# Landmark queries and keys kept apart: an audio tower on eight cores, its score stage recast in quadrants and its value loads moved

## The chip, the cores and the metric

The kernel runs on the 8 cores of one Trainium2 chip. Each core computes one of the 8 batches and, for the statistics that span all batches and heads, repeats the small parts of the others; nothing is exchanged. The metric is the time on the device, in microseconds, of the slowest core.

## The reference, cut to what matters

Three layers run one behind the other on x, 8 batches of 371 token windows of 115 values each:

1. Tokens: a product with a 115x128 weight, relu, and a normalisation over all batches and tokens.
2. Nystrom attention (8 heads of 64, 64 landmarks) behind a layer norm. With q, k and v the projections, q_l and k_l the means over runs of 6 padded tokens:

```
attn1 = softmax(q k_l^T);  attn2 = softmax(q_l k_l^T);  attn3 = softmax(q_l k^T)
z = attn2^T / (max row sum * max column sum over all batches and heads)
six times: z = 0.25 z (13 I - xz (15 I - xz (7 I - xz))),  xz = attn2 z
out = attn1 z (attn3 v) + convolution of v over 33 taps;  x = x + out w_out + b_out
```

3. A feed-forward layer: the distance of each token to 128 positions gives a softmax of 128 weights, which weigh 128 products of the token with 128x128 value matrices (value_weight, 8.4 MB in float32); the sum goes through one more 128x128 product.

## The kernel before, in words

Everything is written by hand, one instruction list for each engine in program order, joined by named semaphores; no planner reorders it. The 371 tokens and one row of padding ahead stand in 3 tiles of 126 rows.

The stretch that the change touches runs like this on TensorE (the functions are printed below):

- After the token products, `head_products` forms, for each head, the 128x128 product of the query weight with the key weight (and its transpose), 16 products in all; ScalarE keeps them in g_k and g_q (`head_products_kept`, line 752), scaled.
- `landmark_keys(n, p)` (line 398) multiplies g_k with the landmarks of 4 batches; ScalarE and VectorE copy the 8 results into big_a (lines 821 and 1229). So big_a is "key times query weight", 128 long, and `landmark_scores(q, k)` (line 405) takes two batches at a time: all 128 rows of the array by 64 columns, 512 wide, 8 heads in one. The own batch's scores come apart (line 426).
- `own_keys` (line 435) forms b_own from g_q in two halves: four heads ahead of `landmark_scores(2, 0)`, four behind the first product of the pseudo-inverse; GpSimd copies a_own out of big_a.
- VectorE takes maxima of the scores, subtracts them, sums the exponentials and inverts the sums (lines 1234, 1239, 1244, 1251); TensorE sums columns (line 476); the two maxima make the factor with which six iterations of the pseudo-inverse start (line 453 is each product of 8 heads). The other work of the attention fills the gaps of these iterations (`fill`).
- In the sixth iteration VectorE forms the row sums of attn1, `sums1(i)` (lines 1343, 1345), GpSimd multiplies with their inverses (line 1118), TensorE turns the tile (`a1_transposed`, line 516), projects the convolved values (line 505) and forms gw (line 617), ScalarE keeps gw (line 956), and `attention_out` (line 628) follows.
- From there on TensorE runs 96 chunks of the value products, three matmuls of 512 columns each (lines 682 to 684), and ScalarE, VectorE and GpSimd weigh and add them.

GpSimd also issues the value loads: `high_load(k)` (line 1081) brings a megabyte to v_hi, ScalarE and VectorE write its rounded negative to v_lo (lines 841 and 1258), and `low_added(k)` (line 1098) adds the same megabyte to v_lo by an accumulating DMA. All of these go through one DMA queue in order.

Of the kernel before, what the change touches and what calls it, by code (L numbers as in the profile page):

```python
# [22 lines left out]
P = 128  # L23
# [33 lines left out]
ZR = 4  # L57
# [3 lines left out]
FIRST = TILE - LEAD  # L61
DBANK = (2, 3, 6, 7, 0, 1, 2, 3)
# [13 lines left out]
def audio_tower(nc, win_in, pack_a_in, pack_b_in, pack_c_in, pack_d_in, wqkt_in, rows_in, vw, out):  # L76
    with ExitStack() as ctx:
# [57 lines left out]
        LATER = 2 * SUMS * GRP * P + ZR * CHUNK + 3 * TILES * P + 3 * TP  # L135
# [6 lines left out]
        a_own = sb("a_own", [P, HM], at=early)  # L142
        b_own = sb("b_own", [P, HEADS, M], at=early)
# [14 lines left out]
        xhi = sb("xhi", [P, TILES, TILE], F32R)  # L158
        xlo = sb("xlo", [P, TILES, TILE], F32R)
# [14 lines left out]
        wqkt = sb("wqkt", [P, 2 * PAIRS, P], at=first)  # L174
# [10 lines left out]
        g_q = sb("g_q", [P, HEADS, P], at=front)  # L185
        g_k = sb("g_k", [P, HEADS, P], at=front)
        landmarks = sb("landmarks", [P, B, M], at=front)
        big_a = sb("big_a", [P, B, HEADS, M], at=front)

        squares = big_a[:].rearrange("p b h m -> p (b h m)")[:, 0:B * TILES * P].rearrange("p (n c) -> p n c", c=P)  # L190

        z_tok = big_a[:].rearrange("p b h m -> p (b h m)")[:, B * TILES * P:(B + 2) * TILES * P]\
# [16 lines left out]
        R = slice(0, TILE)  # L209

# [40 lines left out]
        def part(i, g):  # L251

            return acc[R, i % 2, g * GRP:(g + 1) * GRP, :]
# [9 lines left out]
        def low_room(eng, c):  # L263
# [4 lines left out]
            if c * CHUNK + CHUNK > FREE_1:  # L268
                eng.wait_ge(s["sim2_mm"], TWOS)
                eng.wait_ge(s["b_mm"], 2)  # L270
                eng.wait_ge(s["a_kept"], 1)
# [26 lines left out]
        def _(pe):  # L298
# [25 lines left out]
            pe.wait_ge(s["relu"], 6)  # L324
            head_products(4, 0, PAIRS)


            pe.wait_ge(s["ld_b"], 16)
# [64 lines left out]
            def landmark_keys(n, p):  # L393
# [16 lines left out]
            pe.wait_ge(s["g_evac"], 4)  # L410
# [14 lines left out]
            for hd in range(HEADS):  # L425
                mm = pe.matmul(bank[1][half(hd), cols(hd // 2, M)], landmarks[:, 0, :], big_a[:, 0, hd, :],
                               start=True, stop=True)
# [5 lines left out]
            def own_keys(hds):  # L433
                for hd in hds:
                    mm = pe.matmul(bank[4][:, cols(hd, M)], g_q[:, hd % 2 * PAIRS + hd // 2, :], landmarks[:, 0, :],
                                   start=True, stop=True)
                mm.then_inc(s["b_mm"], 1)
# [623 lines left out]
        def _(pool):  # L1061
# [21 lines left out]
            for k in range(VLOADS - 2):  # L1083
                high_load(k)
# [514 lines left out]
```

## Time and profile before

| what | us |
|---|---|
| median of the 3 runs shown | 173.61 (157.31, 173.61, 174.68) |
| the profiled execution, whole | 157.6 |
| its span on the slowest core, core 7 | 155.8 |
| spans of the cores | 154.4 to 155.8 |

The profile follows core 7. Its rows give the start of a group and its length, both in us; the length of a group of matmuls holds the flight of the last one.

### The profile page before, as it was taken

How to read it: one execution, taken by the hardware profiler on the slowest of the kernel's cores; microseconds unless marked ns; L12 is line 12 of the kernel's file. 1: busy time of each engine (PE TensorE's matmuls, PEld its weight loads, DVE VectorE, ACT ScalarE, POOL GpSimd, SP SyncE). 2: the span in 40 equal slices, each digit the busy share in tenths (PEclk: the TensorE clock that was granted, in tenths of full speed). 3: DMA queues.
4: the chain of work that ended last, by engine and by line, in shares of the span. 5: the costliest groups of instructions: out<-in, count | busy, mean ns of one | idle time of the engine just before them, and what ended most of it. 6: DMA issues, size and time to landing. Idle time of an engine off the chain costs nothing.

```text
span 155.8 us, 3738 instructions; the slowest of 8 cores (154.4 to 155.8 us)
## 1 busy us (share of the span) xinstructions
PE 147.2 (94%) x1252; PEld 112.2 (72%) x1252; DVE 122.7 (79%) x409; ACT 118.0 (76%) x361; POOL 75.5 (48%) x87
## 2 busy tenths in 40 slices
PE   7778998999999999999799999999999999999992
PEld 3346974766666775998687688887787887777881
DVE  0148998798998966665558899998999898999891
ACT  3246996768689678787379999888888878887870
POOL 4005930047001020022720069999699985988970
PEclk9999999999999999999999999999999999999998
DMA  5898899999999999940089991000000000000000
GB/s 117 190 293 303 209 311 315 334 328 334 324 236 208 217 217 210 221 103 2 4 137 219 212 210 36 0 2 2 4 0 0 0 16 0 2 0 6 0 17 16
DMA packets 4238, 20.87 MB, mean 134 GB/s; under 512 B 469, under 2 KB 1576, under 8 KB 2040
## 3 DMA queue, kind: packets, MB, share of 16 engines
q0 software_dynamic: 2304, 16.78, 43.8%
q1 hardware_dynamic: 1765, 3.75, 9.1%
q8 instruction: 10, 0.16, 0.4%
q10 hardware_dynamic: 150, 0.10, 0.2%
q14 instruction: 9, 0.07, 0.2%
HBM read 20.44 MB, written 0.19 MB: 132 GB/s over the span
## 4 chain that ended last, share of the span: by engine, by line
PE 64%; ACT 10%; DVE 10%; POOL 5%; DMA 4%; issue 3%; SPq 1%; DVEq 0%; POOLq 0%
PE bank L682 11%; PE bank L684 11%; PE bank L683 10%; PE bank L453 7%; POOL acc L1138 5%; PE bank L398 5%; DMA win<-win_in 4%; PE bank L310 3%; PE bank L462 2%; ACT d L767 2%; PE bank L389 2%; PE bank L505 1%; PE bank L628 1%; PE bank L457 1%; DVE big_a L1184 1%
## 5 line engine op out<-in xcount | busy, mean ns | idle before, releaser
L1138 POOL TENSOR_TENSOR acc<-acc,zring 126x512 f32<-126x512 f32 x41 | 53.9, 1331 | 17.7 <-ACT zring L1033 15.5
L1033 ACT ACTIVATE zring<-bank,fa 126x128 f32<-126x128 f32 x168 | 47.5, 394 | 8.5 <-PE bank L684 8.4
L1512 DVE SCALAR_TENSOR_TENSOR acc<-bank,fa,acc 126x128 f32<-126x128 f32 x182 | 49.2, 341 | 2.8 <-PE bank L684 2.7
L682 PE MATMUL bank<-v_hi,xhi 128*126 128x512 f32 x95 | 38.2, 402 | 0.2 <-DVE acc L1509 0.2
L684 PE MATMUL bank<-v_hi,xlo 128*126 128x512 f32 x95 | 37.6, 396 | 0.0
L683 PE MATMUL bank<-v_lo,xhi 128*126 128x512 f32 x95 | 37.4, 394 | 0.0
L682 PEld LDWEIGHTS bank<-v_hi,xhi 128*126 128x126 f32 x95 | 17.7, 187 | 4.9 <-issue 0.9
L684 PEld LDWEIGHTS bank<-v_hi,xlo 128*126 128x126 f32 x95 | 17.7, 186 | 4.3
L683 PEld LDWEIGHTS bank<-v_lo,xhi 128*126 128x126 f32 x95 | 17.8, 187 | 4.1
L1098 POOL DMA_DIRECT2D v_lo<-vw x8 | 7.1, 1133 | 17.2 <-ACT v_lo L841 17.2
L841 ACT ACTIVATE v_lo<-v_hi 128x512 fp32r<-128x512 f32 x22 | 12.9, 624 | 0.0
L1118 POOL TENSOR_TENSOR e<-e,s 126x512 f32<-126x512 f32 x3 | 3.2, 1063 | 16.7 <-DVE s L1345 16.7
L1147 DVE BATCH_NORM_STATS2 bnst<-ht 128x6 f32<-128x371 f32 x8 | 4.4, 547 | 8.7 <-ACT ht L747 8.4
L1081 POOL DMA_DIRECT2D v_hi<-vw x8 | 4.6, 590 | 11.1 <-DMA pack_b<-pack_b_in 11.0
L747 ACT ACTIVATE ht<-bank,pack_a 128x371 f32<-128x371 f32 x8 | 4.6, 571 | 5.6 <-PE bank L310 5.3
L398 PE MATMUL bank<-landmarks,g_k 128*128 128x256 f32 x32 | 8.1, 392 | 0.0
L310 PE MATMUL bank<-win,pack_a 115*128 115x371 f32 x16 | 5.7, 493 | 1.6 <-DMA win<-win_in 1.6
L398 PEld LDWEIGHTS bank<-landmarks,g_k 128*128 128x128 f32 x32 | 5.7, 189 | 1.8 <-issue 1.2
L339 PE MATMUL bank<-pack_b,ht 128*126 128x128 f32 x48 | 6.1, 279 | 0.7 <-DVE ht L1157 0.7
L1108 POOL COPY a_own<-big_a 128x512 f32<-128x512 f32 x1 | 0.6, 627 | 12.0 <-DVE big_a L1229 12.0
L453 PEld LDWEIGHTS bank<-pD,pS 64*64 64x64 f32 x144 | 5.0, 134 | 1.9 <-DVE pD L1375 1.2
L453 PE MATMUL bank<-pD,pS 64*64 64x64 f32 x144 | 5.9, 221 | 0.4 <-ACT pY L910 0.2
(226 smaller groups left out, 265.6 us busy)
## 6 DMA issues: line engine op xcount, KB each, us to landing
v_hi<-vw POOLq DMA_DIRECT2D x8, 1024.0 KB, 18.6
v_lo<-vw POOLq DMA_DIRECT2D x8, 1024.0 KB, 16.5
pack_c<-pack_c_in SPq DMA_DIRECT2D x1, 1152.0 KB, 11.1
win<-win_in SPq DMA_DIRECT2D x3, 324.6 KB, 7.9
wqkt<-wqkt_in SPq DMA_DIRECT2D x1, 512.0 KB, 9.6
win<-win_in SPq DMA_DIRECT2D x2, 162.3 KB, 3.5
rows<-rows_in SPq DMA_DIRECT2D x1, 192.0 KB, 13.2
pack_b<-pack_b_in SPq DMA_DIRECT2D x1, 190.5 KB, 9.2
```

The lines of the kernel that those rows point to most:

```text
L310: pe.matmul(bank[b][:, 0:T], tok_w[0:KW, :], win[0:KW, b, :], start=True, stop=True).then_inc(s["tok_mm"], 1)
L339: mm = pe.matmul(bank[DBANK[b]][R, cols(i)], ht[:, b, tile(i)], centre, start=True, stop=True)
L398: mm = pe.matmul(bank[4 + p][:, cols(q, 256)], g_k[:, q * PAIRS + p, :], landmarks[:, 4 * n:4 * n + 4, :], start=True, stop=True)
L453: mm = pe.matmul(to[r, cols(p, M)], left[r, p, :], right(r, p), start=True, stop=True)
L682: pe.matmul(to[R, :], xhi[:, i, :], v_hi[:, cols(c, GRP), :], start=True, stop=False)
L683: pe.matmul(to[R, :], xhi[:, i, :], v_lo[:, cols(c, GRP), :], start=False, stop=False)
L684: pe.matmul(to[R, :], xlo[:, i, :], v_hi[:, cols(c, GRP), :], start=False, stop=True)\
L841: act.activation(v_lo[:, cols(c, GRP), :], v_hi[:, cols(c, GRP), :].bitcast(F32), ACT.Copy, scale=-1.0)\
L1033: ins = act.activation(to, product_bank(i, c)[R, cols(j)], ACT.Copy, scale=fa[R, i, GRP * c + j:GRP * c + j + 1])
L1098: pool.dma_start(v_lo[:, cols(k, n), :], vw[:, cols(k, n), :], accum_op=ALU.add).then_inc(s[f"ld_v{k}"], 16)
L1138: pool.tensor_tensor(to, to, zring[R, n % ZR, :], ALU.add).then_inc(s["accp"], 1)
L1512: dve.scalar_tensor_tensor(to, prod, w, to, ALU.mult, ALU.add).then_inc(s["acc_step"], 1)
```

## The change: queries and keys apart

What it does, in the order of the program:

- Three leftovers of a tile: the third tile is treated as 120 rows wide (`W[2]`) in place of 126 from the token split on, and xhi and xlo get a row pitch of 128 in place of 126.
- The 16 head products go. TensorE turns the 8 blocks of the query and key weights instead, and waits for pack_b (the identity) ahead of them; ScalarE keeps two 128x512 banks in place of four. The weights move to another place, where the value loads don't write.
- `landmark_keys` keeps its shape but multiplies with the query and with the key weights; its results are now queries and keys of 64 rows for each head, in qk.
- `landmark_scores` becomes two calls of 32 products of 64x64 by 64, each in one quadrant of the array, results in two banks; both banks of a call are signalled at its end.
- Both sides of the own batch, a_own and b_own, come from 16 products with the raw weights ahead of the second call, and from two ScalarE copies; the copy on GpSimd goes. The scale is applied in the exponential of attn1.
- `sums1(2)` stands ahead of the last `new_p` on VectorE in place of behind it; the second half of `project(2)` stands behind gw on TensorE.
- GpSimd issues `high_load(5)` together with 6 and 7, and all three wait for the first call of the landmark scores (sim2_mm 2) in place of the head products.

```diff
-            def head_products(first, left, right):
-
-                for hd in range(HEADS):
-                    r, p = half(hd), hd // 2
-                    mm = pe.matmul(bank[first + hd % 2][:, cols(p)], wqkt[r, left + p, :], wqkt[r, right + p, :],
-                                   start=True, stop=True)
-                    if p == PAIRS - 1:
-                        mm.then_inc(s["g_mm"], 1)
-
+            pe.wait_ge(s["ld_b"], 16)
             pe.wait_ge(s["ld_qk"], 16)
             pe.wait_ge(s["relu"], 2)
-            head_products(0, PAIRS, 0)
-            pe.wait_ge(s["relu"], 6)
-            head_products(4, 0, PAIRS)
-            pe.wait_ge(s["ld_b"], 16)
+            for k, first in enumerate((0, PAIRS)):
+                for p in range(PAIRS):
+                    t = pe.transpose(bank[k][:, cols(p)], wqkt[:, first + p, :], ident)
+                t.then_inc(s["g_mm"], 1)
...
-                for q in range(2):
-                    mm = pe.matmul(bank[4 + p][:, cols(q, 256)], g_k[:, q * PAIRS + p, :],
-                                   landmarks[:, 4 * n:4 * n + 4, :], start=True, stop=True)
+                for k, w in enumerate((w_q, w_k)):
+                    mm = pe.matmul(bank[4 + p][:, cols(k, 256)], w[:, p, :], landmarks[:, 4 * n:4 * n + 4, :],
+                                   start=True, stop=True)
...
-            def landmark_scores(q, k):
-
-                for b in (2 * q, 2 * q + 1):
-                    mm = pe.matmul(bank[k][half(b), :], landmarks[:, b, :], big_a[:, b, :, :], start=True, stop=True)
-                mm.then_inc(s["sim2_mm"], 1)
+            def landmark_scores(g, k):
+
+                for n in range(HEADS):
+                    p, pair = n // 2, n % 2
+                    for b in (4 * g + 2 * pair, 4 * g + 2 * pair + 1):
+                        for odd in range(2):
+                            mm = pe.matmul(bank[k + odd][half(b), cols(PAIRS * pair + p, M)], queries(b, 2 * p + odd),
+                                           keys(b, 2 * p + odd), start=True, stop=True)
+                            if (n, b % 2) == (HEADS - 1, 1):
+                                mm.then_inc(s["sim2_mm"], 1)
...
             landmark_scores(0, 2)
-            landmark_scores(1, 3)
             for p in range(1, PAIRS):
                 landmark_keys(1, p)
-            pe.wait_ge(s["a_evac_a"], 3)
-            own_keys(range(4))
             pe.wait_ge(s["a_evac_a"], 4)
+            for k, (first, landmark_side) in enumerate(((0, keys), (PAIRS, queries))):
+                for hd in range(HEADS):
+                    mm = pe.matmul(bank[(4, 6)[hd % 2]][:, cols(PAIRS * k + hd // 2, M)], wqkt[half(hd), first + hd // 2, :],
+                                   landmark_side(0, hd), start=True, stop=True)
+                    if k and hd // 2 == PAIRS - 1:
+                        mm.then_inc(s["b_mm"], 1)
             pe.wait_ge(s["a_evac_v"], 4)
             pe.wait_ge(s["h_sum"], 1)
             pe.wait_ge(s["p2_done"], 1)
-            landmark_scores(2, 0)
             pe.wait_ge(s["own_exp"], 1)
-            landmark_scores(3, 1)
+            landmark_scores(1, 0)
...
             heads_product(bank[5], x, lambda r, p: ident[r, r], "xt_mm")
-            own_keys(range(4, HEADS))
...
             a1_transposed(2, 5)
-            project(2, (2, 3))
...
                     mm.then_inc(s["gw_mm"], 1)
+            project(2, (2, 3))
...
-            act.activation(b_own[:], bank[4][:].rearrange("p (h m) -> p h m", m=M), ACT.Copy).then_inc(s["b_evac"], 1)
+            for odd in range(2):
+                act.activation(ab_own[:, :, :, odd, :], bank[(4, 6)[odd]][:].rearrange("p (w a m) -> p w a m", w=2, m=M),
+                               ACT.Copy).then_inc(s[("b_evac", "a_kept")[odd]], 1)
...
             pool.wait_ge(s["tok_mm"], B)
-            pool.wait_ge(s["g_mm"], 4)
-            for k in range(VLOADS - 2, VLOADS):
+            pool.wait_ge(s["sim2_mm"], 2)
+            for k in range(VLOADS - 3, VLOADS):
                 high_load(k)
...
                 if k == 5:
                     sums1(1)
+                    sums1(2)
                 if k == ITERS - 1:
                     dve.wait_ge(s["e3_exp"], PAIRS)
                     dve.reciprocal(rr3[:], s3[:]).then_inc(s["rr3_done"], 1)
                     new_p(k)
                 if k == 5:
-                    sums1(2)
```

## Rows read from the trace of the kernel before

**Rows 1.** Busy time by stretch: us, each engine with instructions, PEclk, DMA share, GB/s.
```profile
104.00:126.00 22.00, 22.00 (x98) 17.64 (x97) 20.73 (x73) 18.34 (x66) 20.23 (x16) 1.00 0.00 1
```

**Rows 2.** The chain that ended last, 34 to 47 us: start, us, what.
```profile
34.48 1.72 PE bank L405 x8
36.20 2.80 PE bank L398 x12
...
39.64 0.75 DVE v_lo L1258 x2
...
46.39 0.65 PE bank L476 x32
```

**Rows 3.** TensorE in order of time, with idle time before and its releaser.
```profile
13.79 1.06 PE L316 MATMUL bank<-wqkt 64*128 64x128 f32 x16
...
33.80 0.69 PE L426 MATMUL bank<-big_a,landmarks 128*64 128x64 f32 x16
...
38.83 1.00 PE L435 MATMUL bank<-landmarks,g_q 128*128 128x64 f32 x8
...
41.69 0.68 PE L453 MATMUL bank<-pack_b,x 64*64 64x64 f32 x16
...
43.95 0.65 PE L476 MATMUL bank<-e,inv 128*32 128x64 f32 x32
```

**Rows 4.** Two TensorE lines: shortest, median and longest matmul in ns.
```profile
L316 PE MATMUL bank<-wqkt x32: 272/272/373, 12.8 to 14.6; 64*128 64x128 f32 x32
```
```profile
L453 PE MATMUL bank<-pS x128: 218/218/267, 45.4 to 70.0; 64*64 64x64 f32 x128
```

**Rows 5.** VectorE in order of time, 35 to 42 us.
```profile
35.45 0.67 DVE L1234 TENSOR_REDUCE msim<-bank 128x8 f32<-128x512 f32 x1
...
39.03 0.69 DVE L1229 COPY big_a<-bank 128x512 f32<-128x512 f32 x1 [0.43 <-PE bank L398]
...
41.02 0.69 DVE L1234 TENSOR_REDUCE msim<-bank 128x8 f32<-128x512 f32 x1
```

**Rows 6.** ScalarE in order of time, 38 to 56 us.
```profile
38.16 0.60 ACT L821 ACTIVATE big_a<-bank 128x512 f32<-128x512 f32 x1 [0.65 <-PE bank L398]
...
44.35 0.63 ACT L828 ACTIVATE e<-e 128x512 f32<-128x512 f32 x1 [0.32 <-DVE e L1239]
...
55.25 0.63 ACT L841 ACTIVATE v_lo<-v_hi 128x512 fp32r<-128x512 f32 x1
```

**Rows 7.** All engines in order of time, 73 to 79 us.
```profile
73.76 0.42 DVE L1363 TENSOR_TENSOR pP<-bank,eyes 128x256 f32<-128x256 f32 x1 [1.33 <-PE bank L453]
74.10 0.68 DVE L1343 TENSOR_REDUCE s<-e 126x8 f32<-126x512 f32 x1
75.10 1.04 POOL L1118 TENSOR_TENSOR e<-e,s 126x512 f32<-126x512 f32 x1 [1.58 <-DVE s L1345]
75.40 0.38 ACT L910 ACTIVATE pY<-bank 128x256 f32<-128x256 f32 x1 [1.61 <-PE bank L453]
76.28 0.62 PE L516 MATMUL bank<-pack_b,e 126*128 126x126 f32 x4 [0.93 <-DVE a1t L1414]
77.27 1.09 PE L617 MATMUL bank<-uw,pY 64*64 64x128 f32 x16
77.97 0.38 ACT L956 ACTIVATE acc<-bank 128x256 f32<-128x256 f32 x1 [0.44 <-PE bank L617]
...
78.50 2.00 PE L628 MATMUL bank<-acc,a1t 128*126 128x128 f32 x16
```

**Rows 8.** The wait for pack_b on GpSimd, and the first centring products.
```profile
13.49 3.45 POOL L1081 DMA_DIRECT2D v_hi<-vw  x6 [11.00 <-DMA pack_b<-pack_b_in]
...
15.51 4.41 PE L339 MATMUL bank<-pack_b,ht 128*126 128x128 f32 x36 [0.66 <-DVE ht L1157]
```

**Rows 9.** DMA by stretch: the last two columns are its share and GB/s.
```profile
37.00:40.00 3.00, 3.00 (x20) 2.67 (x20) 2.53 (x7) 2.35 (x11) 1.57 (x2) 1.00 1.04 330
...
68.00:70.00 2.00, 2.00 (x66) 1.90 (x64) 1.93 (x6) 1.72 (x4) 0.97 (x1) 1.00 0.22 45
```

More of the change, by code:

```diff
@@ L61 @@
 FIRST = TILE - LEAD
+WIDTH = tuple(min(TILE, LEAD + T - i * TILE) for i in range(TILES))
 DBANK = (2, 3, 6, 7, 0, 1, 2, 3)
@@ L141, in audio_tower @@
         e3t = sb("e3t", [P, TILES, PAIRS, P], at=early)
-        a_own = sb("a_own", [P, HM], at=early)
-        b_own = sb("b_own", [P, HEADS, M], at=early)
+        ab_own = sb("ab_own", [P, 2, PAIRS, 2, M], at=early)
+        a_own = ab_own[:, 0].rearrange("p a h m -> p (a h m)")
+        b_own = ab_own[:, 1].rearrange("p a h m -> p (a h) m")
         ut = sb("ut", [P, PAIRS, DH], at=early)
@@ L209, in audio_tower @@
         R = slice(0, TILE)
+        W = [slice(0, w) for w in WIDTH]
         def by_block(v):
@@ L425, in _ @@
             for hd in range(HEADS):
-                mm = pe.matmul(bank[1][half(hd), cols(hd // 2, M)], landmarks[:, 0, :], big_a[:, 0, hd, :],
-                               start=True, stop=True)
+                mm = pe.matmul(bank[1][half(hd), cols(hd // 2, M)], queries(0, hd), keys(0, hd), start=True, stop=True)
             mm.then_inc(s["own_mm"], 1)
             landmark_scores(0, 2)
-            landmark_scores(1, 3)
             for p in range(1, PAIRS):
                 landmark_keys(1, p)
[L433 to L437, printed above, removed]
-            pe.wait_ge(s["a_evac_a"], 3)
-            own_keys(range(4))
-            pe.wait_ge(s["a_evac_a"], 4)
+            pe.wait_ge(s["a_evac_a"], 4)
+            for k, (first, landmark_side) in enumerate(((0, keys), (PAIRS, queries))):
[4 more added lines that the diff above has]
+                        mm.then_inc(s["b_mm"], 1)
             pe.wait_ge(s["a_evac_v"], 4)
@@ L460, in query_scores @@
             def query_scores(i, k):
-                pe.wait_ge(s["a_kept"], 1)
-                pe.matmul(bank[k][R, :], y[:, tile(i)], a_own[:], start=True, stop=True).then_inc(s["sim1_mm"], 1)
+                pe.matmul(bank[k][R, :], y[:, tile(i)], a_own, start=True, stop=True).then_inc(s["sim1_mm"], 1)
             pe.wait_ge(s["x_done"], 1)
             heads_product(bank[5], x, lambda r, p: ident[r, r], "xt_mm")
-            own_keys(range(4, HEADS))
             pe.wait_ge(s["sub2"], 1)
@@ L482, in _ @@
             pe.wait_ge(s["b_evac"], 1)
+            pe.wait_ge(s["a_kept"], 1)
             keys_scores(0, 5)
@@ L652, in last_product @@
                     n = slice(c * GRP + 2 * k, c * GRP + 2 * k + 2)
[L653 to L655 removed]
+                    pe.matmul(half_to[W[i], 0:2 * P], xhi[:, i, W[i]], v_hi[:, n, :], start=True, stop=False)
+                    pe.matmul(half_to[W[i], 0:2 * P], xhi[:, i, W[i]], v_lo[:, n, :], start=False, stop=False)
+                    pe.matmul(half_to[W[i], 0:2 * P], xlo[:, i, W[i]], v_hi[:, n, :], start=False, stop=True)\
                         .then_inc(s["yf_mm"], 1)
@@ L681, in products @@
                         break
-                    pe.matmul(to[R, :], xhi[:, i, :], v_hi[:, cols(c, GRP), :], start=True, stop=False)
-                    pe.matmul(to[R, :], xhi[:, i, :], v_lo[:, cols(c, GRP), :], start=False, stop=False)
-                    pe.matmul(to[R, :], xlo[:, i, :], v_hi[:, cols(c, GRP), :], start=False, stop=True)\
+                    pe.matmul(to[W[i], :], xhi[:, i, W[i]], v_hi[:, cols(c, GRP), :], start=True, stop=False)
+                    pe.matmul(to[W[i], :], xhi[:, i, W[i]], v_lo[:, cols(c, GRP), :], start=False, stop=False)
+                    pe.matmul(to[W[i], :], xlo[:, i, W[i]], v_hi[:, cols(c, GRP), :], start=False, stop=True)\
                         .then_inc(s["yf_mm"], 1)
@@ L709, in sum_and_turn_out @@
                 pe.wait_ge(s["z_act"], act_chunks)
-                turned_in([zring[R, n % ZR, cols(j)] for j in range(GRP)], start=True)
+                turned_in(i, [zring[W[i], n % ZR, cols(j)] for j in range(GRP)], start=True)
                 pe.wait_ge(s["accp"], n)
-                turned_in([part(i, 1)[:, j, :] for j in range(GRP)])
+                turned_in(i, [part(i, 1)[:, j, :] for j in range(GRP)])
                 pe.wait_ge(s["acc_step"], passes(i, CHUNKS - 2))
-                turned_in([part(i, 0)[:, j, :] for j in (0, 1)])
+                turned_in(i, [part(i, 0)[:, j, :] for j in (0, 1)])
                 pe.wait_ge(s["z_act"], act_chunks + 1)
-                turned_in([zring[R, (n + 1) % ZR, cols(j)] for j in (0, 1)])
+                turned_in(i, [zring[W[i], (n + 1) % ZR, cols(j)] for j in (0, 1)])
                 pe.wait_ge(s["acc_step"], passes(i, CHUNKS - 1, 1))
-                mm = turned_in([part(i, 0)[:, j, :] for j in (2, 3)], stop=True)
+                mm = turned_in(i, [part(i, 0)[:, j, :] for j in (2, 3)], stop=True)
                 mm.then_inc(s["ot_mm"], 1)
@@ L776, in _ @@
             normalised(1)
[L777 removed]
+            weights_kept(1)
             keep_centred(0)
@@ L1081, in high_load @@
                 pool.dma_start(v_hi[:, cols(k, n), :], vw[:, cols(k, n), :]).then_inc(s[f"ld_v{k}"], 16)
-            for k in range(VLOADS - 2):
+            for k in range(VLOADS - 3):
                 high_load(k)
```

93 lines of the change are left out of this document (42 added, 51 removed).

## The prediction, made before the changed kernel ran

> **What bounds the kernel now.** I first read busy time by stretch. Between 104 and 126 us TensorE is busy for 22.00 of 22.00 us at the full granted clock [rows 1], and so it is, but for short gaps, from 84 us to the tail: 96 chunks of value products follow each other, and the change leaves their count, their order and their columns alone. So the second half is a block of fixed length, and what counts is when it starts. Then I followed the chain that ended last through the first half. From 34.5 to 39 us it is TensorE (scores, then landmark keys), from 39.6 to 46.4 VectorE, then TensorE again with the column sums [rows 2], and up to 73 us the iterations, which the change leaves as they are. Last I read the engines one by one around three joints: who lets VectorE start a score maximum [rows 5], how long ScalarE's copies are beside it [rows 6], and who lets gw and the attention output start [rows 7].
>
> **The start: nothing.** The 16 head products go, and 8 transposes come in their place, behind a new wait for pack_b. Queued behind that wait are all of TensorE's centring products. GpSimd, which waits for the same load, goes on at 13.49 us; the centring products start at 15.51, when VectorE has normalised [rows 8]. Four transposes of a like shape take 0.62 us (line 516) [rows 7], 0.12 to 0.15 us each, so 8 end at about 14.8 us, 0.7 us early. If pack_b came over 0.7 us later, each further us would be lost whole. Two ScalarE copies of 0.60 us go, but ScalarE waits for VectorE's squares behind the first and for TensorE's values behind the second, so this gives nothing.
>
> **The scores in quadrants.** Before, two score calls are 8 instructions in 1.72 us [rows 2]. After, 32 products, each in two passes, are 64 instructions. The trace has no 64x64 products in four quadrants, so I bound the pitch. Pitch is the group's length less one flight, over the count less one. Two at a time (line 453: 0.68 us, 16 instructions, flight 0.22) it is (0.68 - 0.22) / 15 = 31 ns; line 426, 0.69 us, gives the same; four at a time, with 64 moving columns (line 476: 0.65 us, 32 instructions) it is (0.65 - 0.22) / 31 = 14 ns [rows 3, 4]. Below 14 ns nothing in the trace goes. I take 15 ns, since the quadrants are four independent ones like those of line 476, and in the program's order four neighbours never share one: 64 x 15 = 0.96 us, 0.76 less than before for each pair of calls. At 31 ns it is 1.98 us, 0.26 more.
>
> Here a rule of the Trainium skill speaks against the change. TensorE: Matmul & The Clock Gate, "Wait — 56ns, not 53.3ns?", puts a floor of about 25 ns under the distance of matmul starts, however few the columns. The 14 ns of line 476 [rows 3] don't agree with it. By that rule, 64 instructions would be an estimated 1.6 us; it is a rival below.
>
> VectorE gains less than TensorE, for two reasons. First, both banks are now signalled at the end of the call. TensorE starts it at about 34.3 us (line 426's 33.80 and 0.69, less a flight); the last start is 0.96 later and its flight 0.22, so VectorE gets its first maximum at 35.57, where it began at 35.45 [rows 5]. From there to the copy at 39.03 it worked without a pause but for 0.43 us of waiting for TensorE [rows 5]; this wait goes, as TensorE's landmark keys now end some 0.8 us earlier. The copy then starts at 39.03 - 0.43 + 0.12 = 38.7 us, 0.3 earlier, and VectorE is ready for the third maximum at 41.02 - 0.3 = 40.7.
>
> Second, that maximum has to wait for more. **The own sides**, 32 instructions with 64x128 weights, all stand ahead of it; before, 8 did (1.00 us, a pitch of (1.00 - 0.22) / 7 = 110 ns) and 8 stood behind [rows 3]. Line 316 has the same weight shape in two halves of the array: (1.06 - 0.27) / 15 = 53 ns [rows 3, 4], with 128 moving columns against 64 here. If the weights set that pitch it stays 53 ns and the group is 1.7 us; if the columns do, it is down to 27 ns and 0.86 us; if the halves didn't overlap, 3.4. I take 53, because halving the columns didn't bring the 110 ns of line 435 to 53: there weights set the pace. The group starts when ScalarE has copied the third landmark keys of the second four batches: before, 38.16 us after a wait of 0.65 for TensorE, 0.60 long [rows 6]. That wait falls away, but the exponential ahead of it comes 0.12 later, so the copy ends at about 38.2. The own sides run from 38.25 to 39.95, the second score call to 40.9, and with the flight VectorE gets the third maximum at 41.2. That is **0.2 us later** than the 41.02 of before [rows 5].
>
> From there the chain of maxima, differences, exponentials and sums has the same lengths, and both banks are there at once. ScalarE has one copy of 0.60 more between two exponentials; it idled 0.32 us before the last one [rows 6], and the products between that TensorE made for b_own are gone. So both copies end at about 44.4, and the last exponential is wanted at 44.5: hidden, by a tenth. If that cover is gone, up to 0.5 us comes on top. The column sums start 0.2 later, and the iterations keep that to the end.
>
> **The moved sums and projection.** VectorE idled 1.33 us before its step at 73.76 [rows 7], that is from 72.43. The third sums and their inverse take 0.84 (74.10 to the next step at 74.94), end at 73.3, and hold up nothing; ScalarE's exponential for them was long done. GpSimd's second normalisation ended at 75.10 - 1.58 = 73.52; the third follows it at 73.55 and ends at 74.6 in place of 76.14 [rows 7]. TensorE idled 0.93 us before the third turn at 76.28 [rows 7]. The row names a VectorE copy, but that turn waits for GpSimd's third normalisation (a1_norm 3), which ended 0.14 us before. So it starts at 75.3, and with the projection out of the way gw is next late on ScalarE's step that ends at 75.78 [rows 7]: gw starts at 75.85, not at 77.27. What is late next is ScalarE: it has a value copy and the turned tile to keep, about 0.5 to 0.6 us each, before gw. It reaches gw at 76.8 to 77.0, before at 77.97. The attention output starts 0.53 behind it, at 77.35 to 77.5 in place of 78.50: a gain of **1.0 to 1.2 us**, of which I take 1.15. Everything behind moves by as much. The projection is 0.5 us of TensorE's time and lies beside ScalarE's copies.
>
> **The value loads.** Loads 5 to 7 are issued at about 35.6 us by GpSimd, three of some 0.57 us (3.45 us for 6 [rows 8]). Queued behind them are the bias sum and all accumulating loads, which start 2.5 us later. The queue moves 330 GB/s at 37 to 40 us [rows 9], so a megabyte takes 3.2 us; it is dry for about 3 us and ends its fifth accumulating load at about 71.5 instead of 68.5 [rows 9]. The next are issued at 74.6 at the earliest. ScalarE first touches load 5 at 55.25 us [rows 6], and it lands by about 42 (issued at 35.6, a megabyte's 3.2 us and some 3 of latency). Price nothing; if the cover were gone, the queue's 3 us.
>
> **The narrow third tile: nothing.** It has the same instructions and columns, only fewer partitions.
>
> **Sum.** +0.2 - 1.15 = -0.95 us. The profiled execution took 157.6 us (span 155.8, the rest lies around it): **156.6 us**. The median of the runs shown is 173.61, 16 us above it, the lowest 157.31; I forecast on the level of the profile, where each term was read. A measurement of this kernel tells about 2%, 3 us, from no change, so this is a forecast of no change that can be told.
>
> **The rivals.**
> - *Quadrants don't run four at a time (31 ns a piece).* The first call ends 1.0 us later, and so does the first maximum (+1.05); the second call starts 1.05 later and takes another 1.0 more, so the third maximum is 2.2 us late. 157.6 + 2.2 - 1.15 = **158.6**, slower than before. For it: all 64x64 products of this trace have 31 ns; against: each used two quadrants only. It turns to a loss from about 22 ns on. Chance 0.13. At 25 ns, the floor of the skill's TensorE page, the third maximum would be 1.4 late by the same sum: **157.8**; chance 0.12.
> - *The own sides run at 27 ns.* The third maximum comes when VectorE is ready, -0.3: 157.6 - 0.3 - 1.15 = **156.1**; chance 0.15.
> - *The moved sums do nothing*, because ScalarE's step or VectorE's copy holds gw as before: 157.6 + 0.2 = **157.8**. Against: the idle 0.93 us. Chance 0.08.
> - *Something that I priced at nothing*, the queue's 3 us or pack_b: **159 to 161**; chance 0.06. On the other side, the loads taken out of the early stretch could let the first half run over 2 us faster; no row shows a stage waiting for them. Chance 0.08.
>
> **How the numbers follow.** The forecast has 0.38. The range from 155.2 to 158.8 takes in the ends of the pitches (155.9 for 27 ns with 1.2 at the end, 158.6 for 31 ns) and half a us of scatter. Over 2% faster (below 154.4) takes a gain that no row bears out: 0.10. Over 2% slower (above 160.8): 0.06.
>
> **What would show it.** In the changed profile, line by line: 64 score instructions in about 1.2 us with flight; the own sides in 1.9; the third maximum 5.6 us behind the first; the third normalisation right behind the second; gw 1.4 us earlier against the last step, the attention output 1.1. I am wrong if the quadrants share something, if ScalarE's second own copy delays the last exponential, or if a load is late.

## The result, and the profile after

The changed kernel is slower. Over five executions of each on one chip the ratio of the times is 1.0174, with a 95% interval of 1.0147 to 1.020. Four of the five took 159.41 to 160.57 us, where the kernel before took 157.2 to 157.3. The medians of all five are 160.17 and 173.61, since in some executions some cores run at a lower clock throughout; the ratios here and below leave these executions out, and any over 1.5% above its kernel's fastest, and the counts of cores leave out these cores. The forecast was 156.6 us with a range from 155.2 to 158.8. It was wrong by some 3 us, and in its sign.

The profiled execution took 159.41 us, its span on core 2 was 157.6. The first view to open is that of the cores (span, mean granted clock of TensorE):

```profile
core 0: 153.3 us, clock 1.000
core 1: 156.8 us, clock 0.989
core 2: 157.6 us, clock 0.978
core 3: 153.8 us, clock 1.000
core 4: 157.1 us, clock 0.989
```

Before, all cores lay within 154.4 to 155.8 us. Now core 0 is nearly 2 us *faster* than it was (155.2), and core 2 ends 4.3 us behind it. The eight cores do the same work. So the change did two things: it shortened the path where nothing intervened, and it brought something that strikes some cores. The metric is the slowest core, so one struck core is enough.

**Where core 2 lost time.** Three views of it. First TensorE in order of time (start, length, instructions, idle before them and its releaser):

```profile
12.09 1.09 PE L319 MATMUL bank<-pack_b,wqkt 128*128 128x128 f32 x8 [0.73 <-DMA pack_b<-pack_b_in]
14.05 5.92 PE L332 MATMUL bank<-pack_b,ht 128*126 128x128 f32 x36 [0.86 <-DVE ht L1148]
...
34.20 1.10 PE L407 MATMUL bank<-qk 64*64 64x64 f32 x62
38.02 2.00 PE L438 MATMUL bank<-qk,wqkt 64*128 64x64 f32 x32
39.95 1.16 PE L407 MATMUL bank<-qk 64*64 64x64 f32 x64
42.15 0.68 PE L452 MATMUL bank<-xt 64*64 64x64 f32 x16 [0.57 <-ACT xt L854]
...
46.61 0.52 PE L473 MATMUL bank<-e,inv 128*32 128x64 f32 x19 [0.40 <-DVE inv L1242]
48.14 0.42 PE L473 MATMUL bank<-e,inv 128*32 128x64 f32 x13 [1.00 <-issue]
48.49 1.93 PE L452 MATMUL bank<-pS 64*64 64x64 f32 x32
```

The same lines on core 0, which was spared:

```profile
12.85 1.09 PE L319 MATMUL bank<-pack_b,wqkt 128*128 128x128 f32 x8 [1.51 <-DMA pack_b<-pack_b_in]
13.89 4.58 PE L332 MATMUL bank<-pack_b,ht 128*126 128x128 f32 x36
...
45.27 0.66 PE L473 MATMUL bank<-e,inv 128*32 128x64 f32 x32 [0.40 <-DVE inv L1242]
45.85 1.15 PE L452 MATMUL bank<-pS 64*64 64x64 f32 x32
```

Two differences. The 36 centring products take 5.92 us on core 2 and 4.58 on core 0 (4.41 before [rows 8]), and the 32 products of line 452 take 1.93 against 1.15: the same instructions at a lower speed. And on core 2 the 32 column sums at 46.61 fall apart: 19 of them, then 1.00 us with the releaser "issue" (TensorE waited for nothing that the profile shows), then 13.

The second view says what the lower speed is. Busy time by stretch, core 2 (us, each engine with instructions, PEclk, DMA share, GB/s):

```profile
12.00:14.00 2.00, 1.09 (x8) 0.86 (x8) 1.56 (x6) 0.78 (x2) 1.32 (x3) 1.00 1.00 326
14.00:17.00 3.00, 2.95 (x15) 2.95 (x16) 2.85 (x11) 2.51 (x5) 2.77 (x6) 0.57 0.69 195
17.00:20.00 3.00, 3.00 (x25) 3.00 (x25) 2.71 (x22) 2.54 (x7) 1.11 (x3) 0.86 1.02 333
...
42.00:44.00 2.00, 1.33 (x48) 1.07 (x48) 1.90 (x5) 1.31 (x3) 0.00 (x0) 1.00 1.02 246
44.00:46.00 2.00, 1.35 (x18) 0.77 (x18) 1.82 (x3) 1.71 (x5) 0.00 (x0) 1.00 1.12 283
46.00:48.00 2.00, 0.74 (x27) 0.44 (x24) 1.11 (x5) 2.00 (x6) 0.86 (x1) 1.00 0.86 242
48.00:50.00 2.00, 1.86 (x43) 1.77 (x43) 1.16 (x2) 0.01 (x1) 0.00 (x0) 0.64 1.11 311
50.00:52.00 2.00, 2.00 (x12) 1.38 (x11) 0.82 (x4) 1.54 (x5) 0.00 (x0) 0.50 1.01 213
```

The granted clock falls to half (0.50 of 2.4 GHz is 1.2, the lower of its two levels) in the stretches from 14 us on, and again from 48.5. Both times TensorE had worked little just before: 1.09 us of 2.00 at 12 to 14; 1.33, 1.35 and 0.74 of 2.00 in the three stretches from 42 to 48. The kernel before was busy for 2.00, 2.00 and 1.66 us of 2.00 in the same place, and its clock stayed at 1.00 (its core 2, same columns):

```profile
41.00:43.00 2.00, 2.00 (x27) 1.34 (x24) 1.90 (x5) 0.71 (x3) 0.00 (x0) 1.00 1.04 332
43.00:45.00 2.00, 2.00 (x53) 1.51 (x52) 1.79 (x4) 1.56 (x4) 0.00 (x0) 1.00 1.12 287
45.00:47.00 2.00, 1.66 (x54) 1.16 (x54) 1.78 (x6) 2.00 (x7) 0.51 (x1) 1.00 1.02 209
```

The gaps on core 2 are short and many, none over 1.5 us. The Trainium skill describes such a case in TensorE: Matmul & The Clock Gate, "A second HAM failure mode: psum-queue depth-cycling": an engine that pauses briefly and often between groups of matmuls can swing between the two levels. The rows of 42 to 50 us on core 2 agree with that description. They don't say when it happens, as core 0, busy for 1.34 and 1.42 us of 2.00 from 42 to 46, kept its clock.

The third view bears on the gap called "issue". Among the DMA queues is one for instructions, which brings 16 KB at a time. In the stretches of one microsecond in which its packet stands, core 2 and then core 0:

```profile
q8 instruction: 1, 0.02, 6.0%
```
```profile
q8 instruction: 1, 0.02, 8.3%
```

On core 2 that is 45 to 46 us, on core 0 it is 42 to 43. All eight fall in with that: cores 0 and 3 have the packet between 42 and 44 us and no gap in the column sums; five have it between 44 and 46 and core 1, which runs behind the others, between 46 and 48, and these six have a gap of 0.69 to 1.51 us that begins at 46.1 to 48.3. Around it the DMA engines are at 242 to 283 GB/s with the value loads (the windows above); before, the packets came at 36.5 to 38.4 us and 47.8 to 49.2. I read the gap as TensorE waiting for instructions that are late.

Place and time bear this out core by core. On all six the gap stands behind the same matmul, the 19th of these column sums, and it ends 1.15 to 1.47 us after the core's packet has ended. On cores 0 and 3 the packet had ended 1.7 us before TensorE came to that place, and nothing was waited for. That the packet is late because it stands behind the value loads is an inference; experiments 1 and 6 test it.

**The budget.** Stages as differences of starts, the profiled executions:

| stage | before, all cores | after, spared | after, struck |
|---|---|---|---|
| first centring product to landmarks | 10.33 to 10.46 | 10.43 to 10.62 | 11.70 to 11.92 (cores 1, 2, 7) |
| landmarks to third maximum | 15.17 | 15.50 | 15.50 |
| third maximum to the row sums on VectorE | 5.35 | 5.35 | 5.35 |
| row sums to the first product of the iterations | 6.68 | 6.68 (cores 0, 3) | 7.65 to 10.09 (the other six) |
| to ScalarE's copy of gw | 24.82 | 23.54 | 23.54 to 23.80 |
| to the attention output | 0.53 | 0.82 | 0.82 |
| to the first value product | 2.99 | 2.91 | 2.91 |

On a spared core the sum is +0.1 + 0.33 - 1.28 + 0.29 - 0.08 = -0.6 us. On core 2 the clock at the start adds 1.36, the gap and the second fall 2.86; its stretch from the first centring product to the first value product is 3.45 us longer than that of core 7 before (69.43 for 65.98). Its whole span is only 1.8 over that of core 7 before, as its first centring product started 1.46 us sooner (14.05 for 15.51).

Over the five executions, 18 of 38 cores show a mean clock below 0.9935, that is at least one fall. Of the kernel before it is 0 of 400, over the 55 executions of it beside the experiments.

### The profile page after: what moved, and what is told of

Same layout as the page of the kernel before. It is cut to its first block, busy times and chain, and to the rows that moved or that the text cites. A ratio compares the mean times of both kernels' runs of the same rounds, so it can differ in the third digit from the quotient of the medians.

```text
span 157.6 us, 3926 instructions; the slowest of 8 cores (153.3 to 157.6 us)
## 1 busy us (share of the span) xinstructions
PE 147.6 (94%) x1356; PEld 114.2 (72%) x1356; DVE 122.5 (78%) x409; ACT 117.4 (74%) x360; POOL 74.6 (47%) x86
## 4 chain that ended last, share of the span: by engine, by line
PE 70%; DVE 8%; ACT 7%; POOL 5%; DMA 4%; issue 3%; SPq 1%; POOLq 0%; DVEq 0%
PE bank L679 10%; PE bank L680 10%; PE bank L681 10%; PE bank L452 8%; POOL acc L1129 5%; PE bank L391 5%; DMA win<-win_in 4%; PE bank L332 4%; PE bank L460 2%; PE bank L503 2%; PE bank L312 2%; PE bank L382 2%; PE bank L456 2%; PE bank L407 1%; PE bank L438 1%
## 5 line engine op out<-in xcount | busy, mean ns | idle before, releaser
L1129 POOL TENSOR_TENSOR acc<-acc,zring 126x512 f32<-126x512 f32 (+1 forms) x41 | 53.9, 1329 | 17.9 <-ACT zring L1028 15.7
L1028 ACT ACTIVATE zring<-bank,fa 126x128 f32<-126x128 f32 (+1 forms) x168 | 47.3, 393 | 8.6 <-PE bank L681 8.2
L1504 DVE SCALAR_TENSOR_TENSOR acc<-bank,fa,acc 126x128 f32<-126x128 f32 (+1 forms) x182 | 49.3, 339 | 2.7 <-PE bank L681 2.6
L679 PE MATMUL bank<-v_hi,xhi 128*126 128x512 f32 (+1 forms) x95 | 38.2, 402 | 0.2 <-DVE acc L1501 0.2
L680 PE MATMUL bank<-v_lo,xhi 128*126 128x512 f32 (+1 forms) x95 | 37.4, 394 | 0.0
L681 PE MATMUL bank<-v_hi,xlo 128*126 128x512 f32 (+1 forms) x95 | 37.3, 393 | 0.0
L679 PEld LDWEIGHTS bank<-v_hi,xhi 128*126 128x126 f32 (+1 forms) x95 | 17.6, 186 | 5.0 <-issue 0.9
L681 PEld LDWEIGHTS bank<-v_hi,xlo 128*126 128x126 f32 (+1 forms) x95 | 17.6, 185 | 4.4
L680 PEld LDWEIGHTS bank<-v_lo,xhi 128*126 128x126 f32 (+1 forms) x95 | 17.6, 185 | 3.9
L332 PEld LDWEIGHTS bank<-pack_b,ht 128*126 128x126 f32 x48 | 7.2, 238 | 1.1 <-DVE ht L1148 1.1
```

The source lines that it names most:

```text
L332: mm = pe.matmul(bank[DBANK[b]][R, cols(i)], ht[:, b, tile(i)], centre, start=True, stop=True)
L679: pe.matmul(to[W[i], :], xhi[:, i, W[i]], v_hi[:, cols(c, GRP), :], start=True, stop=False)
L680: pe.matmul(to[W[i], :], xhi[:, i, W[i]], v_lo[:, cols(c, GRP), :], start=False, stop=False)
L681: pe.matmul(to[W[i], :], xlo[:, i, W[i]], v_hi[:, cols(c, GRP), :], start=False, stop=True)\
L1028: ins = act.activation(to, product_bank(i, c)[W[i], cols(j)], ACT.Copy, scale=fa[W[i], i, GRP * c + j:GRP * c + j + 1])
L1129: pool.tensor_tensor(to, to, zring[W[i], n % ZR, :], ALU.add).then_inc(s["accp"], 1)
```

## Experiments

Three theories stood against each other. The clock: TensorE is emptier at two places, its clock falls there, and that alone is the loss. The loads: the value loads, now in the middle of the score stage, delay something that the path needs. The sums: the moved sums don't give what was forecast. "Falls" below counts cores with a mean clock below 0.9935; all ratios are against the kernel before on the same chip, with their 95% intervals.

**1. The value loads back in their old place.**

```diff
-            for k in range(VLOADS - 3):
+            for k in range(VLOADS - 2):
                 high_load(k)
...
-            pool.wait_ge(s["sim2_mm"], 2)
-            for k in range(VLOADS - 3, VLOADS):
+            pool.wait_ge(s["g_mm"], 2)
+            for k in range(VLOADS - 2, VLOADS):
                 high_load(k)
```

> The changed kernel with the value loads where they were before: load 5 with the first five, loads 6 and 7 behind the weight transposes. Theory A (the fetch of TensorE's next instructions is held back by the value loads, which now run while it is wanted): the issue stall of 0.7 to 1.5 us inside the column sums (47 us in the changed kernel) is gone on every core, and no core's clock falls at 48 to 52 us; the clock still falls at 14 to 19 us on some cores. Time 157.5 to 158.8, about 1 to 1.5 us below the changed kernel. Rival B (the 104 added TensorE instructions alone run the fetch dry, wherever the loads stand): the stall stays, 159.4 to 160.5.

Measured: 0.9994 [0.9974, 1.0013], no different from before; falls 17 of 70, no gap in the column sums. That ratio rests on four executions of 156.57 to 157.39 us. Two more took 159.01 and 159.08, each by core 0 alone (157.2 and 157.3 us, mean clock 0.989 and 0.978); the ratio doesn't hold them, and neither has a profile. With them the mean is 157.7 us, where the changed kernel's is 159.9. So with the loads in their old place most of the loss is gone, and in two executions of six it came back. The loads are the larger trigger of the loss, not the only one.

In the profile the clock falls on two cores, at 44 to 50 us, one of them the slowest (155.6 us), without a gap of TensorE ahead of it. At 14 to 19 us it falls on none, against the expectation and without any filler. Nor does the forecast gain appear: three cores have a gap of 0.34 to 0.73 us in the second score call, and from the landmarks to the third maximum all eight take 15.63 to 16.46 us, where the changed kernel takes 15.50.

**2 and 3. A cover for TensorE at the start: the 16 head products, 32 small instructions, back around the transposes** (results unused), with the loads late and with the loads early.

```diff
+            filler(0)
             pe.wait_ge(s["ld_b"], 16)
             for k, first in enumerate((0, PAIRS)):
...
+            pe.wait_ge(s["relu"], 6)
+            filler(4)
```

> The changed kernel with the 16 head products of before put back around the transposes as filler: same weights, same banks, results read by nobody. Theory A (TensorE's clock falls at 14 to 19 us because the engine stands still longer between the token products and the centring products): the granted clock is 1.00 from 11 to 23 us on all cores, the 36 centring passes take 4.4 to 4.6 us again in place of 5.9 to 6.1, and the time falls by 1 to 1.6 us on the cores that had the drop; the stall at 47 us stays, so 158.0 to 159.2. Rival (the clock there is chance, not tied to the missing work): drops as often as before the filler, 159.4 to 160.5.

> Both edits at once. If the two losses are all that hides the forecast gain, the slowest core is 1.0 us below the kernel before: 156.0 to 156.8, clock 1.00 on nearly all cores. If the gain itself (moved sums, 1.15 us) doesn't exist on the slow cores, 157.3 to 158.

Measured: 1.0155 [1.0114, 1.0196] with falls 16 of 32, and 1.0144 [1.0078, 1.0211] with falls 18 of 42. No core's clock fell at 14 to 19 us in either profile. But without the filler none did in the profiles of experiments 1 and 6 either: it is 3 of 24 cores without a filler there, all three in the changed kernel's own profile, and none of the cores with one. This points at the idleness of the start and doesn't show it. And the time stayed. The second run is the surprise: loads early, and yet 1.4% slower. Its profile has the gap again, on four cores (0.64 to 1.05 us at 46), and behind three of these a fall at 46 to 54 us. The only difference to experiment 1 is 32 instructions ahead on TensorE. That speaks for the late instruction packet: what matters is where in TensorE's list the packet's boundary falls and when the packet comes, not the loads alone.

**4. The moved sums and projection alone, in the kernel before** (run twice).

```diff
                 if k == 5:
                     sums1(1)
+                    sums1(2)
...
                 if k == 5:
-                    sums1(2)
                     dve.wait_ge(s["e3_exp"], PAIRS)
```

> The kernel before with one part of the change alone: the third sums ahead of the last step on VectorE, the second half of the third projection behind gw on TensorE. My step gives 1.0 to 1.2 us less: 156.1 to 156.4 against 157.3. Rival (something else holds gw, such as VectorE's copy of the second turned tile): no change, 157.2 to 157.5.

> The kernel before with the moved sums and projection alone, once more, beside the repaired versions on the same chip: 155.8 to 156.1, below all of them, since it has neither the score stage's cost nor falls of the clock nor stalls.

Measured: 0.9915 [0.9891, 0.9939] and 0.9929 [0.9901, 0.9957], 155.8 to 156.3 us, cores 153.0 to 154.5; falls 0 of 34 and 0 of 46. In microseconds 1.1 to 1.3 less: the forecast term of 1.15 is right, the third theory falls, and this is the fastest version of all. All engines at its end stage (core 1 of the first run; start, length):

```profile
71.72 2.04 POOL L1118 TENSOR_TENSOR e<-e,s 126x512 f32<-126x512 f32 x2 [2.33 <-DVE s L1345]
...
74.54 0.65 PE L516 MATMUL bank<-pack_b,e 126*128 126x126 f32 x4
74.65 0.38 ACT L910 ACTIVATE pY<-bank 128x256 f32<-128x256 f32 x1 [1.61 <-PE bank L453]
75.92 0.39 ACT L956 ACTIVATE acc<-bank 128x256 f32<-128x256 f32 x1
76.20 0.70 PE L505 MATMUL bank<-pack_c,rest 128*126 128x128 f32 x4
76.74 1.92 PE L628 MATMUL bank<-acc,a1t 128*126 128x128 f32 x16
```

The two normalisations stand together as one group of 2.04 us, as forecast; gw on ScalarE starts 1.27 us behind the last step's copy, where it took 2.57 [rows 7]. The attention output is 0.82 behind gw, not 0.53, because the moved projection (line 505) stands between the two.

**5. The late loads alone, in the kernel before.**

```diff
-            pool.wait_ge(s["g_mm"], 4)
-            for k in range(VLOADS - 2, VLOADS):
+            pool.wait_ge(s["sim2_mm"], 2)
+            for k in range(VLOADS - 3, VLOADS):
                 high_load(k)
```

> The kernel before with the value loads alone moved as in the change: 5 to 7 behind the second score product. If the late loads cost by themselves (they keep the queue busy while TensorE's next instructions are fetched), an issue stall or a fallen clock shows between 40 and 52 us and the time is 0.5 to 1.5 us above 157.2. If they only cost together with the changed kernel's emptier and more fragmented TensorE, the time is 157.0 to 157.5 and there is no stall.

Measured: 1.0061 [1.0032, 1.0091], falls 0 of 70. Alone the loads cost 0.6%, in the changed kernel 1.8% (1.0174 against 0.9994 in experiment 1), or 1.4% with that experiment's two long executions counted. More than half of it comes only from both together. What they cost here are two things: the third maximum is 0.41 us later, behind a slowed step of VectorE (last section), and a gap of 0.41 to 0.86 us stands in the sixth iteration of every core, where the kernel before has 0.14 to 0.25 (core 1, the chain that ended last):

```profile
72.75 0.39 ACT pY L910
73.15 0.79 issue
73.94 0.70 PE bank L453 x15
```

**6. The late loads later still: behind the second score call.**

```diff
-            pool.wait_ge(s["sim2_mm"], 2)
+            pool.wait_ge(s["sim2_mm"], 4)
             for k in range(VLOADS - 3, VLOADS):
```

> The changed kernel with loads 5 to 7 held back further, to the end of the second score call (41 us in place of 36). If the stall inside the column sums is the fetch standing behind freshly issued value loads, the fetch that landed at 44 to 46 us now lands before or just when the loads start and the stall of 0.7 to 1.5 us shrinks or goes, with the time at 158 to 159; a later fetch may stall in its place. If the number of instructions alone makes the stall, it stays at 0.7 to 1.5 us and the time at 159.4 to 160.5.

Measured: 0.9969 [0.9944, 0.9995], barely faster than before; falls 18 of 76. Nothing but the wait of three loads differs from the changed kernel, and the instruction packet now begins at 39.5 to 41.0 us on all eight cores, where it began at 42.5 to 46.3. It is ahead of the loads, and the column sums are whole again (core 2):

```profile
45.86 0.65 PE L473 MATMUL bank<-e,inv 128*32 128x64 f32 x32 [0.40 <-DVE inv L1242]
46.44 1.15 PE L452 MATMUL bank<-pS 64*64 64x64 f32 x32
```

It doesn't reach experiment 4, since the score stage costs its 0.33 us, the iterations are up to 0.7 us longer on some cores, and the clock still falls on some. One of them is core 4, at 44 to 48 us, without any gap called "issue" ahead, after 1.04 us of work in 2.00:

```profile
42.00:44.00 2.00, 1.04 (x40) 0.77 (x36) 1.90 (x6) 1.66 (x4) 1.94 (x4) 1.00 0.36 98
44.00:46.00 2.00, 2.00 (x18) 0.94 (x17) 1.73 (x5) 1.88 (x4) 2.00 (x3) 0.51 1.04 315
```

So the fall doesn't need the gap. The gap makes it likelier: with the start filled in both, 17 of 30 cores fall in experiment 8, with the gap, and 7 of 62 in experiment 9, without one in the column sums.

**7. Loads early, and wide matmuls in both empty places** (three of 512 columns at the start, and 512, 512 and 256 between the products from 41 to 46 us; results unused).

```diff
             heads_product(bank[5], x, lambda r, p: ident[r, r], "xt_mm")
+            wide(512)
...
             column_sums(1)
+            wide(512)
```

> The changed kernel with the early loads, and with six matmuls of 512 or 256 columns that nobody reads, as few instructions as can be: two ahead of the wait for pack_b, one behind the transposes, three in the gaps of TensorE between 41 and 46 us. Theory: the clock falls because TensorE stands still too much, so it is 1.00 on all cores at 11 to 23 and at 42 to 52 us; no stall over 0.8 us; time 155.9 to 156.6, at or below the kernel before with the moved sums alone (155.9). Rival (fillers delay the path or move the fetch boundary as the small fillers did): 157 to 159.

Measured: 0.9996 [0.9972, 1.002], falls 0 of 76. With TensorE filled at both places the clock fell on no core, where it fell on 17 of 70 without the fillers (experiment 1), so it is TensorE's idleness that lets it fall. In the profile of experiment 1 all of it fell at 44 to 50 us; for the start this run shows no more than experiments 2 and 3 (core 0, the stretches where it fell elsewhere):

```profile
14.00:17.00 3.00, 3.00 (x24) 2.52 (x23) 2.96 (x11) 2.62 (x5) 2.84 (x7) 1.00 0.81 211
...
44.00:46.00 2.00, 2.00 (x21) 1.04 (x20) 1.79 (x4) 1.72 (x5) 0.00 (x0) 1.00 1.03 213
```

The executions of 159 us are gone too: eight lie between 157.08 and 157.71. It brings no time over the other four of experiment 1, because the filler costs what it saves: the centring products start at 14.7 to 16.2 us, where they started at 14.2 to 15.5 before, the stretch from the row sums to the iterations takes 6.84 us instead of 6.68, and two cores have gaps of 0.4 to 0.8 us.

**8. The wide filler at the start alone, loads late.**

```diff
+            for _ in range(2):
+                pe.matmul(bank[0][:], wqkt[:, 0, :], wqkt[:, 0:PAIRS, :], start=True, stop=True)
             pe.wait_ge(s["ld_b"], 16)
```

> The changed kernel, loads as changed, with only the three wide fillers at the start. Theory: clock 1.00 from 11 to 23 us on all cores, centring passes 4.4 to 4.6 us; the stall at 47 us stays and the clock may still fall behind it; 158.5 to 159.5. If the clock at the start is not tied to TensorE's standing still, drops remain there.

Measured: 1.0167 [1.0105, 1.0228], falls 17 of 30, in the profile none of them at the start, four at 48 to 54 us, behind gaps of 1.04 to 1.61 at 46.5, and one at 42 to 48. So the first fall (some 1.3 us on three cores) isn't what sets the time of the slowest core; the gap and the second fall are.

**9 and 10. The loads later still (experiment 6), with the wide filler at the start, and with two more of 256 columns at 41 and 44 us.** The edits are those of 6 and 8, and `wide(256)` in the two places of 7.

> The changed kernel with loads 5 to 7 behind the second score call and the three wide fillers at the start only. If both sparse stretches let the clock fall on their own, the falls at 13 to 19 us are gone and those at 42 to 48 us stay, so about 1 core in 5 still has one: 156.6 to 157.4, no better than the loads alone (156.9) as the fall behind the column sums sets the slowest core. If the start is the main place, no core falls and the time is 156.0 to 156.4.

> The same with two more fillers of 256 columns in TensorE's gaps at 41 and 44 us, half as wide as in the kernel with early loads and wide fillers, so that the path to the column sums isn't lengthened. Theory: no fall of the clock on any core, no stall in the column sums; what is left is the moved sums' gain less the score stage's 0.33 us and the fetch stalls late in the iterations: 156.2 to 156.9. If narrower fillers no longer hold the clock, falls at 42 to 48 us come back and it is 157.

Measured: 1.0059 [1.0040, 1.0078] with falls 7 of 62, and 1.0121 [1.0085, 1.0157] with falls 0 of 28. Both miss: slower than 6, though the clock falls less or not at all. The gap is back, further down the stream (core 2 of run 9):

```profile
53.38 0.52 PE L456 MATMUL bank<-pY,pP 64*64 64x64 f32 x12
54.91 0.33 PE L456 MATMUL bank<-pY,pP 64*64 64x64 f32 x4 [1.00 <-issue]
```

In run 10 it is 0.43 to 1.09 us at 54 us on every core, with more at 62 to 75 on some. Three or five products more on TensorE, and not one DMA different, brought a gap of a microsecond to a place where 6 had none, in the middle of a group that waits for no new data.

**All profiles together: the place and the time.** The 13 kernels' profiles hold 54 gaps of 0.3 us or more between matmuls that are called "issue". By the number of matmuls that the trace has ahead of them they stand at five places of TensorE's list, whatever line of the kernel lies there: behind 341, 467, 594, 721 and 972 matmuls, to within three. These places are 126 or 127 matmuls apart, the last one about twice that. And each ends 0.90 to 1.56 us after a 16 KB packet has ended. The longer wait of experiment 5 in the sixth iteration, which the profile puts down to ScalarE, is one place more, behind 842: all eight cores go on there 1.25 to 1.54 us after the packet's end, where in the kernel before the packet had ended 2.9 to 3.8 us earlier.

So the count of instructions fixes the place, and the packet's time decides whether there is a gap. In experiment 1 the cores came to place 467 from 1.27 to 1.88 us after the packet, just in time. With 32 instructions ahead (experiment 3) that place lies earlier in the work, in the product ahead of the column sums, and all eight cores went on there 1.25 to 1.46 us after the packet. This shows the gap to be a late instruction packet. That the loads make it late is shown by experiment 6 against the changed kernel; in what way (a queue, or the DMA engines shared with them) is not.

## Why the prediction was wrong

- **"The value loads ... Price nothing": this step failed, and it is the largest.** It asked who needs the loaded data and how long the queue runs dry. It didn't ask what else the DMA engines carry then. What came late with the loads were TensorE's own instructions: their packet began at 42.5 to 46.3 us in place of 39.5 to 41.0 (6), and six cores stood for 0.69 to 1.51 us. Cost: 0.6% alone (5), 1.4 to 1.8% in this kernel (after against 1).
- **"The start: nothing": failed as well, by a mechanism that no step had.** On core 2 the transposes ended 0.86 us before the centring products (forecast 0.7); on core 0, where pack_b came last, these followed them without a pause, at 13.89 us, which is no later than on any other core. But on three of eight cores the clock fell right there, some 1.3 us each. To take work off an engine with slack was priced at nothing. That this work was the cover of its clock is shown for the score stage, where a TensorE that is done sooner stands idle longer (7 against 1); for the start it is likely and not shown (2, 3). Of the rivals none had the clock. The last, something priced at nothing, gave 159 to 161 us and a chance of 0.06, and its time came true, but neither of the two causes that it named.
- **The scores in quadrants: right.** 64 instructions in 1.16 us, less one flight of 0.22 over 63 is a pitch of 15 ns (forecast 15). The rival of 31 ns and that of 25 ns fall.
- **The own sides: right.** 32 in 2.00 us: (2.00 - 0.27) / 31 = 56 ns, forecast 53. The rival of 27 ns falls.
- **The third maximum: right in kind, a little late.** It stands 5.87 us behind the first (41.24 - 35.37), forecast 5.6, and was released by the score call. Against the landmarks it is 0.33 us later, forecast 0.2. The second score call starts 1.93 us behind the own sides (39.95 - 38.02), forecast 1.70: 0.1 of that is the pitch. Core 2, VectorE in order of time:

```profile
35.37 0.69 DVE L1225 TENSOR_REDUCE msim<-bank 128x8 f32<-128x512 f32 x1 [0.53 <-PE bank L407]
38.09 0.85 DVE L1267 TENSOR_TENSOR x<-x,own 128x256 f32<-128x256 f32 x1
41.24 0.69 DVE L1225 TENSOR_REDUCE msim<-bank 128x8 f32<-128x512 f32 x1 [0.25 <-PE bank L407]
```

- **ScalarE's copies stay hidden: right.** The two take 1.06 us together, and the exponential behind them still waited 0.29 for VectorE, where it waited 0.32 before [rows 6] (core 2, ScalarE in order of time):

```profile
43.23 1.06 ACT L858 ACTIVATE ab_own<-bank 128x512 f32<-128x512 f32 x2
44.58 0.63 ACT L821 ACTIVATE e<-e 128x512 f32<-128x512 f32 x1 [0.29 <-DVE e L1230]
```

- **The moved sums: right.** Forecast -1.15; -1.28 at gw, +0.29 at the attention output, -0.08 behind it make -1.07, and experiment 4 -1.1 to -1.3 as a whole. The forecast said that the projection would lie beside ScalarE's copies; it lies beside gw's copy but ends 0.29 after it, and this part isn't hidden (core 2 after, all engines):

```profile
79.75 0.38 ACT L951 ACTIVATE acc<-bank 128x256 f32<-128x256 f32 x1
80.03 0.71 PE L503 MATMUL bank<-pack_c,rest 128*126 128x128 f32 x4
80.57 1.92 PE L625 MATMUL bank<-acc,a1t 128*126 128x128 f32 x16
```

- **The narrow tile: nothing seen.** The stages behind it agree to 0.2 us; it wasn't tried alone.
- **Two sums of the prediction don't come out of their own terms.** 34.3 + 0.96 + 0.22 is 35.48 us for the first maximum, not 35.57; and 27 ns with a gain of 1.2 gives 157.6 - 0.3 - 1.2 = 156.1, not 155.9. Neither moves the forecast or the range by more than 0.2 us.

What stays open: which core is struck. At the start, cores 0 and 5 stood still longer before the transposes (1.51 and 1.94 us) than core 2 (0.73), and their clock stayed up, while cores 3, 4 and 6 were busy for 1.09 or 1.10 us of 2.00 from 12 to 14, like core 2, and kept theirs too. In experiment 1 core 0 was busy for 1.33 and 1.47 us of 2.00 from 42 to 46 us, as little as the struck ones, without a fall. That no filled stretch fell in any profile is shown (experiments 2, 3, 7, 8); a rule that tells a fall from the length of the idle time isn't.

## What to carry to other kernels

When a change takes work off TensorE beside the path, write down how full each stretch stays, since that work may be the cover of its clock; where the slowest of eight cores counts, a fall on one core in four is enough. When DMAs are moved, ask not only who needs their data but what else the DMA engines carry then, and mark the packets of the instruction queue beside them, with the places of the engine's list at which it waits for one. Run the parts of a bundled change alone: here one part by itself is 0.7 to 0.9% faster, and the bundle 1.7% slower.

## What the runs showed of the hardware

- TensorE's gaps "for nothing", 0.3 to 1.7 us long, stand only at places some 126 matmuls apart or a multiple of that, in the 13 profiles here, and end 0.90 to 1.56 us behind a 16 KB packet of the instruction queue. A few instructions more, filler or not, move or bring such a gap into a group far behind (experiments 3, 9, 10).
- VectorE was slowed by GpSimd. The product x<-x,own took 0.85 us (above, at 38.09) while GpSimd added the bias (37.67 to 38.67); where the two didn't meet, as in experiment 5, it took 0.43 (below, at 37.41). There in turn two copies to v_lo met the bias sum and took 1.17 us together, for 0.75 before [rows 2], and this is what put the third maximum 0.41 later (core 1 of run 5, VectorE and GpSimd in order of time):

```profile
37.41 0.43 DVE L1276 TENSOR_TENSOR x<-x,own 128x256 f32<-128x256 f32 x1
...
38.48 1.00 POOL L1112 TENSOR_TENSOR h<-h,rows 126x384 f32<-126x384 f32 x1
38.93 1.17 DVE L1258 TENSOR_SCALAR v_lo<-v_hi 128x512 fp32r<-128x512 f32 x2
```

The Trainium skill, SBUF — State Buffer, "SBUF: two separate sides", says that VectorE and GpSimd share one pair of ports, and that an operation of the one that needs it can hold off the other for its whole length. The traces agree: both times VectorE's work ended after GpSimd's operation had (38.94 against 38.67 us, and 40.10 against 39.48).
